# Attention steps of sixteen slots written out, with two PSUM banks handed on in turn and quantised rows two steps ahead

## What was changed

The step loop is written out in full for twelve steps, -1 to 10. Quantising and the first norm now work on batch s+2, the projections on batch s+1, scores on batch s, context and output projection on s-1, second norm and gate on s-2, and the choice of experts is split over s-2 (to the sixth score) and s-3 (the rest). The q and k products are four of one 128x256 block each, v and the output projection two each, every one in a slot of its own, with the banks pX and pY in turn. GpSimd's two subtractions and ScalarE's copy between them are done in halves, the scatters of a batch follow the subtractions and the norm factors of the step, and x2 and slot_u have three buffers. The vector of the tile table (treg) moves into a part of V. The core of the diff (removed lines are left out but for GpSimd's and the head of ScalarE's; helpers without a changed body too):

```diff
-MBANK = (1, 0, 0, 1)
-MSLOT = (4, 8, 13, 16)
+NX = 3
+MSLOT = (4, 9, 13, 0)
...
+        pX, pY = pF
+        p_mT = (pX[:, S:2 * S], pY[:, S:2 * S], pY, pX)
+        p_qk = (pX, pY, pX, pY)
...
+        STEPS = range(-1, B + 3)
...
+        def c_head(s, i):
+
+            b, h = (s, i - LAG) if i >= LAG else (s - 1, i + H - LAG)
+            return (b, h) if on(b) else None
+
+        def m_group(s, i, later=0):
+
+            if i - later not in MSLOT:
                 return None
-            lag, g = (1 if i else 2), MSLOT.index(at_i)
-            return (s - lag, g) if 0 <= rep - lag < B else None
+            g = MSLOT.index(i - later)
...
-                if on["S"]:
-                    pool.wait_ge(slots_ok, s - 4 + 1)
-                    pool.wait_ge(x2_ok, s - 4 + 1)
+            def scatters(r, first, last):
+                for n in range(first, last):
+                    t, k = n // TOPK, n % TOPK
+                    pool.indirect_dma_start(xs[:, :], bass.IndirectOffsetOnAxis(slot_u[r % NX][:, t, k:k + 1], 0),
+                                            x2[r % NX][:, t, :], None).then_inc(scat_ok[r % NX], 16)
+
+            def rest(q, w):
+                pool.wait_ge(qk32_ok, q * 4 + 2 * w + 2)
+                if q >= 1:
+                    pool.wait_ge(part1_ok, q * 2 - 1 + w)
+                mm = slice(2 * w, 2 * w + 2)
+                pool.tensor_tensor(qkr[:, mm, :], qk32[:, mm, :], parts[:, 0, mm], ALU.subtract).then_inc(rest_ok, 1)
+
+            def third(q, w):
+                pool.wait_ge(part1_ok, q * 2 + w + 1)
+                if q >= 1:
+                    pool.wait_ge(qk_in, q * 192)
+                mm = slice(2 * w, 2 * w + 2)
+                pool.tensor_tensor(parts[:, 2, mm], qkr[:, mm, :], parts[:, 1, mm], ALU.subtract).then_inc(part2_ok, 1)
...
+            def step(s):
+                a, q, x, r = s + 2, s + 1, s - 2, s - 3
+                if on(x):
+                    pool.wait_ge(var2_ok, x + 1)
+                    if x >= 1:
+                        pool.wait_ge(x2_ok, x)
+                    factors(x, mv2_eps, rstd2, rstd2_ok)
+                if on(q):
+                    rest(q, 0)
+                    rest(q, 1)
+                    third(q, 0)
+                if on(a):
+                    pool.wait_ge(var_ok, a + 1)
+                    if a >= 1:
+                        pool.wait_ge(xn_ok, a)
+                    factors(a, mv_eps, rstd, rstd_ok)
+                if on(q):
+                    third(q, 1)
+                if on(r):
+                    pool.wait_ge(slots_ok, r + 1)
+                    pool.wait_ge(x2_ok, r + 1)
                     apart(pool)
-                    scatters(s - 4, rep - 4, range(0, 3))
-                if on["A"]:
-                    pool.wait_ge(var_ok, s + 1)
-                    if rep >= 1:
-                        pool.wait_ge(xn_ok, s)
-                    factors(s, mv_eps, rstd, rstd_ok)
-                if on["S"]:
-                    scatters(s - 4, rep - 4, range(3, TOPK))
-                if on["A"]:
-
-                    pool.wait_ge(qk32_ok, s * 4 + 4)
-                    if rep >= 1:
-                        pool.wait_ge(part1_ok, s)
-                    pool.tensor_tensor(qkr[:, :, :], qk32[:, :, :], parts[:, 0], ALU.subtract).then_inc(rest_ok, 1)
-                    pool.wait_ge(part1_ok, s + 1)
-                    if rep >= 1:
-                        pool.wait_ge(qk_in, s * 192)
-                    pool.tensor_tensor(parts[:, 2], qkr[:, :, :], parts[:, 1], ALU.subtract).then_inc(part2_ok, 1)
-                if on["D"]:
-                    pool.wait_ge(var2_ok, s - 2 + 1)
-                    if rep >= 3:
-                        pool.wait_ge(x2_ok, s - 2)
-                    factors(s - 2, mv2_eps, rstd2, rstd2_ok)
-
-            pipeline(pool, step)
-            pool.wait_ge(slots_ok, B)
-            pool.wait_ge(x2_ok, B)
-            scatters(B - 1, B - 1, range(TOPK))
+                    scatters(r, 0, QT * TOPK)
...
+            def step(s):
+                a, q, d, x = s + 2, s + 1, s - 1, s - 2
                 for i in range(H):
-                    if mg := m_group(s, rep, i):
-                        b, g = mg
-                        n = b * NM + g
-                        act.wait_ge(mT_ok, n + 1)
-                        if g >= 2:
-                            act.wait_ge(max_in[g - 2], (b + 1) * 16)
-                        elif rep - 1 > 0:
-                            act.wait_ge(max_in[g + 2], b * 16)
-                        act.activation(mrows[g % 2][:, :], pF[MBANK[g]][0:MG * QT, 0:P], ACT.Copy).then_inc(mrows_ok, 1)
-                    if head := c_head(s, rep, i):
+                    if i == 1 and on(d):
+                        context(d, 0)
+                    if mg := m_group(s, i, 1):
+                        maxima(*mg)
+                    if i == 2 and on(q):
+                        act.wait_ge(xnT_ok, q + 1)
+                        act.activation(xT[:, :, :].rearrange("p c t -> p (c t)"), pY[:, :], ACT.Copy).then_inc(xT_ok, 1)
+                    if i in (3, 4, 5, 6) and on(q):
+                        qk_unit(q, i - 3)
+                    if i in (6, 8) and on(q):
+                        second(q, (6, 8).index(i))
+                    if i == 7 and on(x):
+                        rows_out_of(x)
+                    if i == 9 and on(x):
+                        rows_T(x)
+                    if i == 9 and on(d):
+                        context(d, 1)
+                    if i == 12 and on(x):
+                        gate_exp(x)
+                    if i in (10, 12) and on(q):
+                        v_unit(q, (10, 12).index(i))
+                    if i == 13 and on(d):
+                        context_T(d)
+                    if i == 14 and on(a):
+                        normalised(a)
+                    if head := c_head(s, i):
...
+            def residual(d, t):
+                dve.wait_ge(wo_ok, 2 * d + t + 1)
+                apart(dve)
+                own_row = emb[:, d * QT + t, :]
+                dve.tensor_tensor(own_row, pF[t][:, 0:D], own_row, ALU.add).then_inc(res_ok, 1)
+
+            def step(s):
+                a, d, x, r = s + 2, s - 1, s - 2, s - 3
                 for i in range(H):
...
+                    if i == 0 and on(x):
+                        residual(x, 1)
+                    if i == 0 and on(r):
+                        ties(r)
+                    if i == 1 and on(x):
+                        dve.wait_ge(res_ok, 2 * (x + 1))
+                        norm_stats(cd, token_row(x), stats2)
+                    if i == 1 and on(r):
+                        chosen(r)
+                    if i == 2 and on(x):
+                        norm_aggr(cd, x, stats2, mv2, mv2_eps, var2_ok, rstd2_ok)
+                    if i == 2 and on(r):
+                        share(r)
+                    if i == 3 and on(a) and a:
+                        ca.start(a)
+                        quantise(a, 0)
+                        quantise(a, 1)
+                    if i == 4 and on(a) and a:
+                        quantise(a, 2)
+                        straight_through(a, 0)
+                    if i == 5 and on(a) and a:
+                        straight_through(a, 1)
+                    if i == 6 and on(a) and a:
+                        norm_stats(ca, token_row(a), stats)
+                    if i == 7 and on(d):
+                        context(d, 0)
+                    if i == 7 and on(a) and a:
+                        norm_aggr(ca, a, stats, mv, mv_eps, var_ok, rstd_ok)
+                    if i == 8 and on(r):
+                        places(r)
+                        slots(r)
+                    if i == 9 and on(r):
+                        top_slots(r)
+                        weights(r, 0, 4)
+                    if i == 10 and on(r):
+                        weights(r, 4, 9)
+                    if i == 11 and on(d):
+                        context(d, 1)
+                    if i == 11 and on(r):
+                        weights(r, 9, QT * TOPK)
+                        row_tail(r)
+                    if i == 12 and on(x):
+                        sigmoid(x)
+                    if i == 13 and on(x):
+                        scores(x)
+                        groups(x)
+                    if i == 14 and on(x):
+                        allowed(x)
+                        sixth(x)
+                    if i == 15 and on(d):
+                        residual(d, 0)
+                    if i == 15 and on(x):
+                        sixth_of(x)
...
+            def maxima_T(b, g):
+                pe.wait_ge(max_ok, (b * NM + g + 1) * MG)
+                pe.transpose(p_mT[g][0:MG * QT, 0:P], nmax[:, g * MG:(g + 1) * MG, :].rearrange("p h t -> p (h t)"),
+                             ident[:, :]).then_inc(mT_ok, 1)
...
+                    if i == 0 and on(s - 1):
+                        if s >= 2:
```

(244 more changed lines are left out.)

347 lines of the change are left out of this document (78 added, 269 removed).

## What the kernel has to compute

```python
table = jnp.concatenate([quantize_ste(tws[i] * tss[i], TIER_BITS[i]) for i in range(4)], axis=0)
h = jnp.take(table, input_ids, axis=0)                     # 8 x 256 tokens, 256 wide
...
q = (x @ Wq.T + bq).reshape(b, s, h, d).transpose(0, 2, 1, 3)   # x = layernorm(h); k, v alike; 16 heads of 16
scores = jnp.einsum('bhqd,bhkd->bhqk', q, k) / jnp.sqrt(jnp.float32(d))
scores = scores + slopes[None, :, None, None] * dist[None, None]
attn = jax.nn.softmax(scores, axis=-1)
ctx = jnp.einsum('bhqk,bhkd->bhqd', attn, v)
h = h + ctx @ Wo.T + bo
...
scores = jax.nn.sigmoid(logits) + gate_bias                # logits = layernorm(h) @ gate_w.T, 64 experts
topk_w, topk_i = lax.top_k(masked_scores, K)               # 4 of 8 groups, then 6 experts
h = h + shared + routed                                    # one shared and 64 routed experts
```

## The kernel as it stood

| | |
|---|---|
| time, median of 3 runs | 891.58 us (890.85 to 891.76) |
| profiled execution: its time / span | 887.8 us / 886.0 us |
| TensorE, VectorE, ScalarE, GpSimd busy over the span | 67%, 68%, 48%, 39% |
| TensorE's granted clock, mean over the span | 0.892 |
| same, 300 to 340 us / 600 to 700 us | 0.80 / 1.00 |

### Its profile

One profiled execution on the slowest core, in us unless ns is written; L12 is line 12 of the kernel. 1 busy time (PEld: TensorE's weight loads), 2 busy tenths in 40 slices (PEclk: granted clock), 3 DMA queues, 4 the chain that ended last, 5 costly groups with the idle time before them and its releaser, 6 DMA issues.

```text
span 886.0 us, 16489 instructions
## 1 busy us (share of the span) xinstructions
PE 596.1 (67%) x3937; PEld 456.3 (51%) x3937; DVE 606.2 (68%) x1672; ACT 427.4 (48%) x719; POOL 345.5 (39%) x376
## 2 busy tenths in 40 slices
PE   2130000337888878787867737899999999999983
PEld 1120000214545554454534337788888888888882
DVE  5689999244466867667677374666676666666578
ACT  3677772205645554454543310556555555555410
POOL 7850000201202526353541555355555555555500
PEclk9999999958879686978987657999999999999996
DMA  8999992266656162635660213655675655555396
GB/s 324 408 421 425 426 403 101 43 140 92 130 126 72 65 85 84 79 91 70 113 166 23 77 64 114 173 164 173 198 223 170 184 182 165 152 151 163 94 405 255
DMA packets 71884, 154.93 MB, mean 175 GB/s; under 512 B 10590, under 2 KB 53909, under 8 KB 67974
## 3 DMA queue, kind: packets, MB, share of 16 engines
q1 hardware_dynamic: 55846, 114.67, 45.8%
q0 software_dynamic: 13056, 36.55, 11.4%
q10 hardware_dynamic: 2942, 3.25, 1.0%
HBM read 153.63 MB, written 45.56 MB: 225 GB/s over the span
## 4 chain that ended last, share of the span: by engine, by line
PE 44%; DVE 26%; issue 10%; DMA 6%; ACT 6%; POOL 3%; SPq 2%; ACTq 1%; DVEq 0%; POOLq 0%
PE pT L1583 16%; DVE ring L930 10%; PE pF L1591 6%; DMA ring<-in_table 4%; PE pF L1487 3%; PE pS L1573 3%; PE pC L1450 2%; PE pF L1513 2%; ACT ring L861 2%; DVE nmax L1064 2%; POOL xs L668 2%; PE pF L1371 2%; DVE ring L1357 2%; DMA ring<-parts 1%; PE pT L1430 1%
## 5 line engine op out<-in xcount | busy, mean ns | idle before, releaser
L710 POOL DMA_INDIRECT ys<-ring x160 | 153.6, 960 | 136.9 <-DVE ring L1314 71.6
L1583 PE MATMUL pT<-ring 128*128 128x128 f32 x1280 | 173.9, 279 | 16.1 <-ACT ring L861 10.4
L1583 PEld LDWEIGHTS pT<-ring 128*128 128x128 f32 x1280 | 155.3, 191 | 28.6 <-ACT ring L861 18.7
L1064 DVE TENSOR_REDUCE nmax<-pS 128x2 f32<-128x512 f32 x128 | 86.9, 688 | 96.8 <-PE pS L1390 90.5
L861 ACT ACTIVATE ring<-ring 128x768 f32 x160 | 133.8, 837 | 20.7 <-PE pF L1591 15.5
L668 POOL DMA_INDIRECT xs<-x,slot_u x96 | 94.9, 988 | 66.5 <-DVE slot_u L1203 39.9
L732 ACT ACTIVATE ring<-ring 128x3072 f32<-128x3072 f32 (+3 forms) x36 | 89.8, 2502 | 44.1 <-DMA ring<-in_table 44.1
L930 DVE TENSOR_TENSOR ring<-ring 128x3072 f32<-128x3072 f32 (+3 forms) x32 | 98.9, 3089 | 7.8 <-ACT ring L732 6.6
L1321 DVE TENSOR_TENSOR ring<-ring,pT 128x128 f32<-128x128 f32 x160 | 45.6, 285 | 79.2 <-ACT ring L846 78.3
L1591 PE MATMUL pF<-ring 128*128 128x256 f32 x320 | 95.7, 381 | 0.3 <-DVE ring L1321 0.3
L846 ACT ACTIVATE ring<-pT 128x128 f32<-128x128 f32 x160 | 44.1, 275 | 98.6 <-PE pT L1583 98.6
(11 more groups left out here) (256 smaller groups left out, 1020.0 us busy)
## 6 DMA issues: line engine op xcount, KB each, us to landing
ring<-in_experts SPq DMA_DIRECT2D x160, 384.0 KB
ring<-in_table SPq DMA_DIRECT2D x30, 1536.0 KB, 13.9
ring<-xs SPq DMA_DIRECT2D x160, 137.0 KB
ring<-parts SPq DMA_DIRECT2D x96, 128.0 KB, 5.5
ring<-ys SPq DMA_DIRECT2D x8, 1536.0 KB, 17.4
xs<-padrow SPq DMA_DIRECT2D x4, 2192.0 KB, 10.5
ys<-ring POOLq DMA_INDIRECT x160
ring<-in_table SPq DMA_DIRECT2D x3, 768.0 KB, 6.0
```

The source lines that it names most:

```text
L710: pool.indirect_dma_start(ys, bass.IndirectOffsetOnAxis(row_u[:, j:j + 1], 0), y_t[j], None)\
L1064: dve.tensor_reduce(nmax[:, i, :], pS[i % 2][:, :].rearrange("p (t k) -> p t k", t=QT), AX_X, ALU.max, negate=True).then_inc(max_ok, 1)
L1583: ins = pe.matmul(pT[j % 2][:, w * P:(w + 1) * P], stage[j % NSTAGE][:, c * 2 * P + w * P:c * 2 * P + (w + 1) * P], xT_t[j % 2][:, c * P:( ...
```

## A guess before measuring

It took a loop through all engines to close each 39.87 us step; opened, VectorE and TensorE bound it at 35 us. Seven steps give 34 us, the first step about 7, the drain loses 2: -39 us, 852 us, range 826 to 880.

## Timing with the edit

Faster: a run takes 4.7% less time than it did.

The kernel takes 847.15 us (846.93 to 854.29) against 891.22 us before, a ratio of 0.953 (95% interval 0.9477 to 0.9582). The profiled execution took 846.93 us with a span of 845.1 us.

The account below looks back on a forecast made before the run.

Parts of the forecast that it names:

- The clock: TensorE's busy time per step: 32.52 us at a granted clock of 0.80 would be about 26 us at the full clock.
- The step that failed: Step's closing loop through all engines: first norm's factors come only behind GpSimd's scatters; opening it takes 39.87 to 35 us.
- Slots for the small products: Products in the step are spread so that a bank's reader has a slot to finish in; no separate size given.
- A step: Steady stretch: 39.87 us falls to an estimated 35 us; seven steps give back 7 x 4.9 = 34 us.
- a floor by VectorE: New step is set by VectorE's 29 us with its small gaps, and by TensorE.
- The first step: Scores of batch 0 to those of batch 1, 32.26 us: loses its quantising and norm, about 7 us less.
- The drain: Between the last residual and the last scatter: more in-order work, 2 us lost.
- The other side: Banks handed on every slot: late VectorE slots stop TensorE, clock stays low; 41 us a step, about 899 us; slower 0.10.

## Looking back

### Why the forecast held, and where it did not

**The cause.** The kernel is faster because its steps are shorter: from the first scores of batch 1 to the last transpose of row maxima (the stretch, below) it takes 229.4 us where it took 270.4. The runs divide these 40.9 us in two parts.

The first part is two waits that lay one behind the other in TensorE's program: the transposes of row maxima (22.3 us of idle in five steps) and, hidden behind them, the transposes of the normalised rows. They were taken away in the kernel before with its steps written out, which by itself took 886.3 us (ratio 0.9945 to the kernel before). With quantising and first norm one batch ahead it took 882.0 us (0.9879, with an interval of 0.9804 to 0.9953 that holds the 0.9945), with the transposes of row maxima late in their slot 878.8 us (0.9859), with both 859.9 us (0.9636): 0.7% and 0.9% alone, 3.1% together. The trace of each, in us, with the drain that follows up to the first expert tile:

| kernel | stretch | TensorE busy | idle | granted clock | drain |
|---|---|---|---|---|---|
| before | 270.4 | 215.6 | 54.8 | 0.81 | 68.6 |
| written out | 267.8 | 210.0 | 57.8 | 0.84 | 69.1 |
| written out, norm one batch ahead | 266.7 | 211.4 | 55.2 | 0.83 | 69.4 |
| written out, row maxima late | 268.8 | 204.6 | 64.2 | 0.86 | 64.1 |
| written out, both | 254.8 | 197.2 | 57.5 | 0.89 | 64.9 |
| after | 229.4 | 190.2 | 39.2 | 0.89 | 78.0 |

Taking either wait away alone leaves the other: in the stretch it saves 1.1 us at most (the 0.9% of the late maxima lies in the drain), and both together save 13.0 us. They save it as busy time at a higher clock; TensorE idles as long as before. The clock of the whole span says the same over several runs: 0.888 to 0.904 written out, 0.919 to 0.929 with both.

The second part is the larger. From the kernel with both to the kernel after the stretch loses another 25.3 us, at the same clock, and 18.3 of them are idle time. They come with the rest of the change, in which the stages are spread over more steps and slots: in five steps of the kernel with both TensorE still waits 6.7 us for VectorE's normalising of the context, 6.1 us for the row maxima and 5.9 us at the same place for a bank that VectorE reads, and after it waits 0.5 us for the first and 0.6 us at the place of the other two. Which part of the spread does this was not tried separately and stays open. The spread takes the first stop away too: in the new kernel with the transposes of row maxima back at the head of their slot that stop was 5.6 us in five steps, and the time 849.6 us. In the total the first part with the writing out is 3.64 of the 4.7%, but only because the rest of the change also makes the drain 13.1 us longer; in the stretch it is 15.6 of the 40.9 us. These are single traces, and the one with both is that of the longest of its four runs (866.15 us), so some us may move between the two parts.

The Trainium skill's page "PSUM — Partial Sum Buffer" (Engine vs sequencer instructions) says that matmuls start and complete in program order; the trace agrees, a wait of 2.03 us of one small transpose held all products behind it (the second line of the fence below).

**The clock.** Said beforehand: TensorE's 32 us a step would shrink toward 26 at the full clock. Measured: 27.8 us busy a step at 0.89, from 32.2 at 0.80; that is 4.4 of the 5.8 us that a step lost in five steps, and 25.4 of the 40.9 us of the stretch. In one step before, TensorE stood still for 2.03 us until 340.70; the pair of score products behind took 0.61 us where it took 0.39 ahead, and the 16 q and k products, which one step earlier had taken 3.72 us, took 5.52 us:

```profile
338.27 0.39 PE L1390 MATMUL pS<-ring 102*128 102x256 bf16 x2
340.70 0.37 PE L1417 MATMUL pF<-ident,nmax 128*8 128x128 f32 x1 [2.03 <-DVE nmax L1064]
...
343.30 0.61 PE L1390 MATMUL pS<-ring 102*128 102x256 bf16 x2
...
346.20 5.52 PE L1487 MATMUL pF<-xT,wqk_p 128*128 128x256 f32 x16
```

The Trainium skill's page "TensorE: Matmul & The Clock Gate" (A second HAM failure mode: psum-queue depth-cycling) describes, for another kernel, short idles between groups of matmuls that make the clock go to and fro between half and full; the means of 0.80 before and 0.89 after, between these two levels, agree. That the stops alone set the clock is not shown: the kernel before written out had 22.4 us of the same stops in five steps and a clock of 0.85. Nor does a higher clock make a step shorter by itself: with the row maxima late and nothing else, five steps at 0.88 had 5.7 us less busy time than the written-out kernel's at 0.85, and 5.8 us more idle time.

**The step that failed: what closed a step.** The forecast put the closing of a step on GpSimd's scatters, with the first norm's factors waiting behind them, because the chain of waits passes through the scatters. The timeline of the kernel before has the factors wait 2.41 us longer, for VectorE's last statistic (at 341.81 for 0.16 us), when the scatter had ended at 339.64. GpSimd's rows:

```profile
338.21 1.43 POOL L668 DMA_INDIRECT xs<-x,slot_u  x1 [0.30 <-issue]
342.06 0.72 POOL L660 TENSOR_TENSOR rstd<-mv_eps,half 128x2 f32<-128x2 f32 x1 [2.41 <-DVE mv_eps L1053]
```

And the whole loop through the norm was not the first to bind: quantising and norm a batch ahead, alone, gave 0.7%, within the noise. The stop at the row maxima, the largest wait of TensorE, was not named at all.

**Slots for the small products.** It was also said that a bank's reader now has a slot to finish in. With the four q and k products, the two of v and the two of the output projection back to back in the new kernel the time was 846.6 us: no gain from that.

**Sizes.** A step was put at 35 us and is 33.6 us; a floor by VectorE was expected, but it is busy 26.8 of these 33.6 us, and the largest single wait is now 3.0 us a step for the DMA of the maxima. In SyncE's queue its issue stands behind eight part loads (6.43 us), but they do not make the wait: ScalarE's copy of the maxima ends at 361.83, 0.55 us ahead of the issue, and the transfer takes 5.08 us from its issue. The queue and ScalarE in the kernel after:

```profile
355.90 6.43 SPq L503 DMA_DIRECT2D ring<-parts  x8
362.38 0.72 SPq L513 DMA_DIRECT2D ring<-mrows  x1
```

```profile
361.58 0.25 ACT L786 ACTIVATE mrows<-pF 8x128 bf16<-8x128 f32 x1
```

In the four longest of these waits the issue came 1.3 us or less behind the copy, and the transfer took 4.9 to 6.3 us.

The first step was put 7 us shorter and is 7.9. The drain was put at 2 us more and is 9.4 us longer, while the steps were put at 34 us less and gave 40.9. In the drain GpSimd runs twelve scatters ahead of the second norm's factors of the last batch: their input was done at 469.09 (468.93 and 0.16 us, VectorE), they ran at 473.48, right behind the last scatter:

```profile
472.50 0.96 POOL L664 DMA_INDIRECT xs<-x,slot_u  x1 [0.30 <-issue]
473.48 0.73 POOL L657 TENSOR_TENSOR rstd<-mv_eps,half 128x2 f32<-128x2 f32 x1
```

That is 4.4 us of the 9.4, read from the trace; the factors of the batch before waited 3.9 us in the same way (input done at 443.58, run at 447.53), and TensorE stood still for 5.8 us until 450.30. Another order was not tried. That the total of 852 us came so close to 847.15 is luck: the steps' larger gain and the drain's larger loss offset each other.

**The other side.** Late VectorE slots that stop TensorE at every bank, with 41 us a step, did not come: in five steps TensorE waits 5.5 us (4.6, 0.6 and 0.3) for VectorE to release one of the two banks, 1.1 us a step. The 899 us given for it do not come out of its own terms: seven steps of 41 us and 4 us of drain add 12 us to 891.6, some 903 us, or 896 with the first step 7 us shorter.

### What to carry to other kernels

Rank the waits of the engine that runs in program order by line, and ask of each which wait stands next behind it: two stops in a row look worthless to remove one at a time (0.7% and 0.9%) and are worth 3.1% together. Compare stretches, not only totals: the 0.9% lay in the drain, and a drain 13.1 us longer hid part of what the rest of the change gave. Where work runs slow behind a stop, price that work too, not only the idle time, and look whether the next wait takes it back. A chain that passes through an instruction does not prove that what follows waited for it: the timeline's own releaser tells. The same holds for a transfer that stands behind others in a queue: compare when it was ready with when it was issued.

### What had not been expected of the hardware

Two kernels with nearly the same idle time in five steps had different clocks: the kernel after 29.0 us idle at 0.89, the one with its q, k, v and output products put back to back again 29.1 us idle (166.42 - 137.32) at 0.94, busy 138.99 and 137.32 us. Idle time alone does not give the clock. In the kernel before, written out and with only quantising and norm a batch ahead, the longest of five steps had the highest clock (length; busy time of TensorE, its weight loads, VectorE, ScalarE, GpSimd; granted clock, DMA share, GB/s):

```profile
297.72:339.19 41.47, 28.91 (x201) 18.36 (x202) 31.47 (x106) 20.12 (x42) 16.77 (x17) 0.92 0.36 76
339.19:377.35 38.16, 31.99 (x201) 20.81 (x201) 28.91 (x106) 20.34 (x42) 19.41 (x20) 0.79 0.49 94
```

It is 3.3 us longer than the next, with 3.1 us less busy time: it holds the longest stop at the maxima (4.5 us), and why its clock is the higher these rows do not show. Writing out the four looped steps gained 0.55%. In one trace of each, five steps were 5.2 us shorter, with TensorE at 0.85 in place of 0.80 and 8 us less busy, but the stretch to the last transpose of row maxima only 2.6 us. The Trainium skill's page "Runtime: NRT & Kernel Launch" (Instruction fetch mechanics) says that a taken branch can force a fetch of instructions before execution goes on, and no run here shows whether the loop's 5 us went there.
